# Causal attention in a two-block transformer kernel: GpSimd zeroes the exponentials above the diagonal, and the four diagonal blocks of a head share one bank and one mask

## The chip, the cores and the metric

One core of a Trainium2 chip runs the whole program. The metric is the device time of one execution in microseconds (us). The engines are TensorE (PE in the profile; its weight loads are PEld), VectorE (DVE), ScalarE (ACT), GpSimd (POOL) and SyncE (SP), which here only issues DMAs.

## The reference, cut to what matters

Two transformer blocks over 8 sequences of 512 tokens, 128 wide. The second of its four parts has causal attention with 16 heads of 8 dimensions:

```python
q = (x @ wq).reshape(b, t, HEADS, HEAD_DIM)
k = (x @ wk).reshape(b, t, HEADS, HEAD_DIM)
v = (x @ wv).reshape(b, t, HEADS, HEAD_DIM)
scores = jnp.einsum('bqhd,bkhd->bhqk', q, k)
mask = jnp.arange(t)[:, None] < jnp.arange(t)[None, :]
scores = jnp.where(mask, -jnp.inf, scores)
attn = jax.nn.softmax(scores / np.sqrt(HEAD_DIM), axis=-1)
ctx = jnp.einsum('bhqk,bkhd->bqhd', attn, v).reshape(b, t, EMB)
```

## The kernel before

The program is a row of phases, each a block of its own, with a barrier between them; the change is inside `phase_causal` (L615) alone. An earlier phase has written q and k of every head to DRAM as stacks of 48 rows (the float32 values split into bfloat16 terms), and v with a column of ones. The phase works on NI = 32 groups of four heads. A group is two pairs (p = 0, 1), and a pair is two heads (e = 0, 1), which lie on partitions 0 and 64 up.

Scores are made twice. **By queries** (`row_tiles`, L747): for each of the four query blocks b, both heads' scores against keys 0 to (b+1)*128 go into one of two PSUM tiles `ps_rows` of two banks, and four small matmuls (`mask`, L738) add -1e30 above the diagonal of the last block, two per head: an identity half as weights, a mask half as moving data. DVE reduces each such tile to the row maxima (`maxima`, L870). **By keys** (`key_tiles`, L765): with keys on the partitions, six fills per pair (head e, key blocks c = (0), (1, 3), (2)) go through three PSUM banks `ps_keys`, each again with mask matmuls on its diagonal blocks, two to a block; the maxima come in as two more rows of the contraction. ACT takes the exponential of each fill into `probs` (`exponentials`, L841). **Sums** (L777): 20 matmuls per pair multiply `probs` by v into `ps_out`; ACT copies `ps_out` to `osb` once per group (`take`, L849).

The maxima's way: the eight row tiles of group n+3 are made in step n; once the maxima of group n+2 are read, PE turns them (`turn_maxima`, L760) in step n, DVE splits them in two bfloat16 rows `mrow` (`split_maxima`, L876), and SP writes these into q by four DMAs (`load_maxima`, L686). `key_tiles` of a group wait for them (`m_loaded`).

The order of the work is written out by hand, and each engine runs its own in order. PE per pair (`step`, L789): key fill 3, rows 0, key fill 4, rows 1, (turn, in pair 0), key fill 5, rows 2, key fill 0 of the next pair, rows 3, key fills 1 and 2 of the next pair, then it waits for all six exponentials of this pair and does the sums. DVE does the maxima and the split; GpSimd does nothing in this phase. SP's order per group (`step`, L701), 17 DMAs in all:

```python
sp.wait_ge(m_split, n + 3)
load_maxima(sp, (s + 2) % SLOTS)            # 4 DMAs
if left >= FIRST:
    load(sp, n + FIRST, (s + FIRST) % SLOTS)  # 5 DMAs
sp.wait_ge(out_sb, n + 2)
# then 8 stores of osb (L713)
```

Ahead of the steps, the row tiles of groups 0, 1 and 2 are made (the prologue). The steps are a loop of 8 groups run three times and 8 more written out, of which the last five load nothing, the last three make no row tiles.

Of the kernel before, what the change touches and what calls it, by code (L numbers as in the profile page):

```python
# [614 lines left out]
def phase_causal(nc, sems, q_stacks, k_stacks, v9_in, mask_in, maskT_in, ident_in, ctx_out):  # L615

    SCALE = DH ** -0.5
    ROWS = 64  # L620
# [8 lines left out]
    FIRST = 5  # L629
    ROUNDS = NI // SLOTS  # L630
    LOADS = 16 * 5
    STORES = 16 * 2 * NT
    with ExitStack() as ctx:
# [11 lines left out]
        v9 = sb("v9", [P, SLOTS, NT, G * VW])  # L645
        halves32 = sb("halves32", [P, 6, P])
        halves = sb("halves", [P, 6, P], BF16)
        ident = sb("ident", [P, P])
        zeros = sb("zeros", [P, 512], BF16)
        mx = sb("mx", [P, 2, G * NT])  # L650
        mrow = sb("mrow", [G * NT, 2, 2, P], BF16)
# [4 lines left out]
        ps_out = bank("ps_out", [P, 512])  # L656
        one_low, one_high, mask_low, mask_high, maskT_low, maskT_high = range(6)

# [42 lines left out]
        def _(sp):  # L701
# [37 lines left out]
        def _(pe):  # L739
            def mask(out, e, low, high, low_cols, high_cols):  # L740

                at = slice(ROWS * e, ROWS * e + ROWS)
                for one, what, (lo, hi) in ((one_low, low, low_cols), (one_high, high, high_cols)):
                    last = pe.matmul(out[:, lo:hi], halves[at, one, :], halves[at, what, lo:hi], start=False,  # L744
                                     stop=(one == one_high), skip_group_check=True)
                return last

            def row_tiles(n, s, p, b):

                ps = ps_rows[b % 2]  # L750
                pe.wait_ge(max_read, 2 * NT * n + NT * p + b + 1)
                for e in range(2):
                    at = slice(ROWS * e, ROWS * e + SK)
                    pe.matmul(ps[:, e, 0:(b + 1) * P], q[at, s, p, b * P:(b + 1) * P], k[at, s, p, 0:(b + 1) * P],  # L754
                              start=True, stop=False, skip_group_check=True)
                for e in range(2):
                    last = mask(ps[:, e, b * P:(b + 1) * P], e, mask_low, mask_high, (0, P), (ROWS, P))
                last.then_inc(rows_ps, 1)

            def turn_maxima(n, s):  # L760

                pe.wait_ge(max_read, 2 * NT * (n + 1) + 2)
                pe.transpose(ps_out[0:G * NT, 0:P], mx[:, s % 2, :], ident[:, :]).then_inc(m_ps, 1)

            def key_tiles(n, s, p, f):  # L765

                e, c = FILLS[f]
                ps = ps_keys[f % BANKS]
                at = slice(ROWS * e, ROWS * e + SK + 2)
                pe.wait_ge(exp_done, NF * (2 * n + p) + f + 1)  # L770
                to = 0
                for j in KEYS[c]:
                    pe.matmul(ps[:, to:to + WIDTH[j]], k[at, s, p, j * P:(j + 1) * P], q[at, s, p, j * P:L],  # L773
                              start=True, stop=False, skip_group_check=True)
# [16 lines left out]
            def step(it, s, left):  # L791
# [4 lines left out]
                for p in range(2):  # L796
# [23 lines left out]

            pe.wait_ge(consts, 16 * 13)
            pe.wait_ge(preset, 4)
            pe.matmul(ps_out[:, :], zeros[:, 0:P], zeros[:, :], start=True, stop=True)
            for n in range(AHEAD):
                pe.wait_ge(loaded[n], LOADS)
                for p in range(2):
                    for b in range(NT):
                        row_tiles(n, n, p, b)
# [11 lines left out]
        def _(act):  # L840
# [26 lines left out]
            take(NI - 1, SLOTS - 1, NI // 2 - 1)  # L867

        @block.vector
        def _(dve):  # L870
            def maxima(n, s, p, b):
                dve.wait_ge(rows_ps, 2 * NT * n + NT * p + b + 1)
                dve.tensor_reduce(mx[:, s % 2, :].rearrange("i (e m) -> i m e", e=2)[:, NT * p + b, :],  # L873
                                  ps_rows[b % 2][:, :, 0:(b + 1) * P], AX_X, ALU.max).then_inc(max_read, 1)

# [7 lines left out]
            def step(it, s, left):  # L883
                n = SLOTS * it + s
                for p in range(2):
                    for b in range(NT):
                        if left >= AHEAD:
                            maxima(n + AHEAD, s + AHEAD, p, b)
                        if p == 0 and b == 1 and left >= 2:
                            split_maxima(n + 2, s + 2)  # L890

            for half in range(2):
                dve.memset(k[ROWS * half + 32:ROWS * half + ROWS, :, :, :], -1.0).then_inc(preset, 1)
            dve.memset(zeros[:, :].bitcast(F32), 0.0).then_inc(preset, 1)
            dve.wait_ge(consts, 16 * 13)
# [3 lines left out]
            for n in range(AHEAD):  # L899
                for p in range(2):  # L900
                    for b in range(NT):
                        maxima(n, n, p, b)
                if n < 2:
                    split_maxima(n, n)
# [1264 lines left out]
```

## Time and profile before

| | |
|---|---|
| median of 3 runs | 2327.81 us (2321.74 to 2329.93) |
| the profiled execution's own time | 2317.44 us |
| its span | 2315.8 us |
| mean granted TensorE clock | 0.822 of full speed |
| causal phase, first DMA to last store issued | 276.0 to 635.6 us |

The profile is of one execution. Shares of busy time: PE 70%, PEld 48%, DVE 61%, ACT 47%, POOL 15%. These are means over phases with different limits, so the argument reads the stretch of the causal phase. Engine names with a q at the end (SPq) are the engine's own queue issuing DMAs; such time is not in the busy shares.

### The profile page before, as it was taken

How to read it: one execution, taken by the hardware profiler on the slowest of the kernel's cores; microseconds unless marked ns; L12 is line 12 of the kernel's file. 1: busy time of each engine (PE TensorE's matmuls, PEld its weight loads, DVE VectorE, ACT ScalarE, POOL GpSimd, SP SyncE). 2: the span in 40 equal slices, each digit the busy share in tenths (PEclk: the TensorE clock that was granted, in tenths of full speed). 3: DMA queues.
4: the chain of work that ended last, by engine and by line, in shares of the span. 5: the costliest groups of instructions: out<-in, count | busy, mean ns of one | idle time of the engine just before them, and what ended most of it. 6: DMA issues, size and time to landing. Idle time of an engine off the chain costs nothing. (4 is left out here: it accounts for less than half of the span.)

```text
span 2315.8 us, 56802 instructions
## 1 busy us (share of the span) xinstructions
PE 1621.8 (70%) x20395; PEld 1101.1 (48%) x20583; DVE 1417.5 (61%) x3148; ACT 1099.5 (47%) x2028; POOL 358.5 (15%) x346
## 2 busy tenths in 40 slices
PE   5434278888724887888553688878787888878537
PEld 2212146666523666666322365555555555555423
DVE  4763376666366877777431376666666666666646
ACT  3332235656602443344242476666666666666303
POOL 1322200000043444444321000000000000000013
PEclk8766668999956998888875699989898889899859
DMA  1115522222155121111188999989999989999441
GB/s 37 41 41 182 181 62 60 51 60 58 31 163 172 46 87 51 60 50 50 52 263 223 318 358 360 344 316 352 318 367 315 368 305 362 320 362 343 157 148 55
DMA packets 220945, 433.41 MB, mean 187 GB/s; under 512 B 54736, under 2 KB 116080, under 8 KB 211280
## 3 DMA queue, kind: packets, MB, share of 16 engines
q1 hardware_dynamic: 202928, 263.61, 37.4%
q10 hardware_dynamic: 12672, 152.05, 15.9%
q0 software_dynamic: 5088, 14.16, 2.1%
q8 instruction: 181, 2.97, 0.6%
q14 instruction: 76, 0.62, 0.1%
HBM read 225.93 MB, written 203.55 MB: 185 GB/s over the span
## 5 line engine op out<-in xcount | busy, mean ns | idle before, releaser
L2043 DVE CUSTOM_DVE_ANT_0 r_shifted<-r_ps_ac,r_shifted 128x512 f32<-128x512 f32 x512 | 352.2, 688 | 324.0 <-PE r_ps_ac L1920 168.1
L2009 ACT ACTIVATE r_probs<-r_ps_keys 128x512 f32<-128x512 f32 x512 | 309.1, 604 | 275.9 <-PE r_ps_keys L1927 228.1
L1927 PE MATMUL r_ps_keys<-r_ident,r_shifted 128*128 128x128 f32 x2048 | 337.5, 290 | 63.0 <-issue 18.7
L1988 ACT ACTIVATE r_wide<-r_ps_wide 128x512 f32<-128x512 f32 (+1 forms) x576 | 328.8, 590 | 77.6 <-PE r_ps_wide L1911 76.7
L1927 PEld LDWEIGHTS r_ps_keys<-r_ident,r_shifted 128*128 128x128 f32 x2048 | 275.1, 150 | 64.9 <-issue 16.5
L1911 PE MATMUL r_ps_wide<-r_r,r_qv 48*32 48x96 bf16 (+12 forms) x6144 | 238.5, 258 | 58.8 <-issue 44.5
L2051 DVE TENSOR_SCALAR r_shifted<-r_shifted,r_mx 128x512 f32<-128x512 f32 x512 | 249.2, 487 | 18.3
L873 DVE TENSOR_REDUCE c_mx<-c_ps_rows 128x2 f32<-128x256 f32 (+3 forms) x256 | 198.0, 817 | 101.7 <-PE c_ps_rows L744 101.0
L846 ACT ACTIVATE c_probs<-c_ps_keys 128x512 f32<-128x512 f32 (+1 forms) x384 | 180.5, 530 | 141.8 <-PE c_ps_keys L744 138.4
L1248 POOL TENSOR_TENSOR e_gu_half<-e_weighed,e_gu_half 128x1024 fp32r<-128x1024 f32 x64 | 155.6, 2433 | 198.6 <-ACT e_gu_half L1383 198.0
L1911 PEld LDWEIGHTS r_ps_wide<-r_r,r_qv 48*32 48x32 bf16 x6144 | 103.4, 95 | 165.3 <-issue 164.1
L1938 PE MATMUL r_ps_out<-r_probs,r_v 128*9 128x128 f32 x4096 | 152.7, 287 | 25.4 <-issue 22.8
L1377 ACT ACTIVATE e_silu<-e_ps_a 128x1024 f32<-128x1024 f32 x64 | 65.8, 1028 | 220.0 <-PE e_ps_a L1308 192.5
L773 PE MATMUL c_ps_keys<-c_q,c_k 50*128 50x512 bf16 (+3 forms) x512 | 127.6, 321 | 42.9 <-DMA c_q<-c_mrow 25.0
L1920 PE MATMUL r_ps_ac<-r_k,r_qu 128*128 128x512 bf16 x325 | 134.8, 415 | 28.1 <-issue 27.6
L124 POOL MEMSET n_norm_consts<- 128x4 f32 x1 | 0.1, 101 | 947.3 <-POOLq L1751 947.3
L1466 DVE TENSOR_TENSOR e_weighed<-e_gu,e_weight_all 128x1024 f32<-128x1024 f32 x64 | 142.3, 2223 | 7.2 <-POOL e_gu_half L1248 0.5
L754 PE MATMUL c_ps_rows<-c_k,c_q 48*128 48x128 bf16 (+3 forms) x512 | 103.1, 332 | 48.0 <-DMA c_v<-v 40.0
L1938 PEld LDWEIGHTS r_ps_out<-r_probs,r_v 128*9 128x9 f32 x4096 | 104.5, 94 | 56.0 <-issue 40.5
L1324 PE MATMUL e_ps_o<-e_gu_half,e_w_half 128*128 128x512 f32 x384 | 120.7, 457 | 8.7 <-POOL e_gu_half L1248 8.7
L1308 PE MATMUL e_ps_b<-e_hT_half,e_w_half 128*128 128x512 f32 x384 | 107.8, 418 | 17.3 <-DVE e_gu L1459 16.8
L1459 DVE TENSOR_TENSOR e_gu<-e_silu,e_ps_b 128x1024 f32<-128x1024 f32 x64 | 77.8, 1215 | 67.0 <-PE e_ps_b L1308 66.4
(200 smaller groups left out, 2452.9 us busy)
## 6 DMA issues: line engine op xcount, KB each, us to landing
skew<-r_wide ACTq DMA_DIRECT2D x64, 2224.0 KB, 11.8
r_shifted<-skew SPq DMA_DIRECT2D x64, 2048.0 KB, 17.2
e_weight_all<-weights SPq DMA_DIRECT2D x8, 2048.0 KB, 7.1
stack<-d_part SPq DMA_DIRECT2D x96, 128.0 KB, 2.7
stack<-b_part SPq DMA_DIRECT2D x48, 128.0 KB, 3.5
stack<-b_part POOLq DMA_DIRECT2D x48, 128.0 KB, 3.6
c_q<-stack SPq DMA_DIRECT2D x64, 96.0 KB, 2.2
c_k<-stack SPq DMA_DIRECT2D x64, 96.0 KB, 2.2
```

The source lines that it names most:

```text
L846: act.activation(probs[:, p, e, at:at + width], ps_keys[f % BANKS][:, 0:width], ACT.Exp, scale=SCALE)\
L873: dve.tensor_reduce(mx[:, s % 2, :].rearrange("i (e m) -> i m e", e=2)[:, NT * p + b, :], ps_rows[b % 2][:, :, 0:(b + 1) * P], AX_X, ALU.m ...
L1248: pool.tensor_tensor(gu_halves[1][:, e % 4, :, :], weighed[:, e % 2, :, :], gu_halves[0][:, e % 4, :, :], ALU.subtract).then_inc(gu_low, 1)
L1466: dve.tensor_tensor(weighed[:, e % 2, :, :], gu[:, e % 2, :, :], weight_all[:, s, e, :].unsqueeze(1).broadcast_to([P, KH, L]), ALU.mult)\
L1911: last = pe.matmul(ps[Q * a:Q * a + Q, frm - lo:to - lo], qv[rows, h, q0 + one:q0 + one + Q], r[rows, g // 2, h, at:at + to - frm], start= ...
L1920: pe.matmul(ps_ac[u % 2][:, :], qu[:, s, h, b * P:(b + 1) * P], k[:, s, h, :], start=True, stop=True)\
L1927: last = pe.transpose(ps_keys[u % 2][:, j * P:(j + 1) * P], shifted[:, s, u, j * P:(j + 1) * P], ident[:, :])
L1938: last = pe.matmul(ps_out[Q * b:Q * b + VW, h * P:(h + 1) * P], v9[:, s, j, h * VW:(h + 1) * VW], probs[:, h % 2, j, b * P:(b + 1) * P], s ...
L1988: act.activation(wide[:, s, c, lo:hi], ps_wide[bk % BANKS][:, 0:hi - lo], ACT.Copy).then_inc(wide_sb, 1)
L2009: act.activation(probs[:, h % 2, :, b * P:(b + 1) * P], ps_keys[u % 2][:, :].rearrange("p (j i) -> p j i", j=NT), ACT.Exp, scale=SCALE).th ...
L2043: dve.tensor_tensor_reduce(out=shifted[:, s, u, :], in0=ps_ac[u % 2][:, :], in1=shifted[:, s, u, :], scale=1.0, scalar=LOWEST, op0=ALU.add ...
L2051: dve.tensor_scalar(shifted[:, s, u, :], shifted[:, s, u, :], mx[:, u:u + 1], None, ALU.subtract).then_inc(s_ready, 1)
```

## The change

By queries, a pair's tiles become three fills instead of four: fill 0 holds the four diagonal blocks of both heads, four blocks side by side in a bank per head, and four mask matmuls (two per head, each over all four blocks) mask them together; fill 1 holds the blocks left of the diagonal of query blocks 3 and 1, fill 2 those of block 2. Their maxima go to `mx_on` and `mx_off`, and DVE joins the two once per group (`join_maxima`); PE's turn waits for that. The join stands at the end of DVE's step, for the group three ahead. By keys, no mask is added; after the two exponentials of a c GpSimd puts zeros above the diagonal in `probs` with `affine_select`, one instruction per key block over both heads (128 x 256 elements): four per pair. PE's sums wait for `selected` instead of for the exponentials. The four DMAs of the transposed mask are gone.

```diff
--- before.py
+++ after.py
@@ phase_causal: constants, tiles, semaphores
+    ROW_FILLS = (tuple((b, b, b + 1) for b in range(NT)), ((3, 0, 3), (1, 0, 1)), ((2, 0, 2),))
+    NR = len(ROW_FILLS)
+    LOWEST = -3.0e38
...
-        halves32 = sb("halves32", [P, 6, P])
-        halves = sb("halves", [P, 6, P], BF16)
+        halves32 = sb("halves32", [P, 4, P])
+        halves = sb("halves", [P, 4, P], BF16)
+        mx_on = sb("mx_on", [P, 2, G * NT])
+        mx_off = sb("mx_off", [P, 2, G * NT])
...
+        max_ready = sem("max_ready")
+        selected = sem("selected")
+        fills_seen = sem("fills_seen")
@@ sync
-            for c, src in enumerate((ident_in, mask_in, maskT_in)):
+            for c, src in enumerate((ident_in, mask_in)):
@@ tensor
-            def mask(out, e, low, high, low_cols, high_cols):
...
-            def row_tiles(n, s, p, b):
...
+            def row_tiles(n, s, p, t):
+                ps = ps_rows[(NR * p + t) % 2]
+                pe.wait_ge(max_read, 2 * NR * n + NR * p + t + 1)
+                to = 0
+                for i, (b, lo, hi) in enumerate(ROW_FILLS[t]):
+                    width = (hi - lo) * P
+                    for e in range(2):
+                        at = slice(ROWS * e, ROWS * e + SK)
+                        last = pe.matmul(ps[:, e, to:to + width], q[at, s, p, b * P:(b + 1) * P],
+                                         k[at, s, p, lo * P:hi * P], start=(t > 0 or i == 0), stop=(t > 0),
+                                         skip_group_check=True)
+                    to += width
+                if t == 0:
+                    for one, what, lo in ((one_low, mask_low, 0), (one_high, mask_high, ROWS)):
+                        for e in range(2):
+                            at = slice(ROWS * e, ROWS * e + ROWS)
+                            last = pe.matmul(ps[:, e, :].rearrange("i (b j) -> i b j", b=NT)[:, :, lo:P],
+                                             halves[at, one, :],
+                                             halves[at, what, lo:P].unsqueeze(1).broadcast_to([ROWS, NT, P - lo]),
+                                             start=False, stop=(one == one_high), skip_group_check=True)
                 last.then_inc(rows_ps, 1)
 
             def turn_maxima(n, s):
-                pe.wait_ge(max_read, 2 * NT * (n + 1) + 2)
+                pe.wait_ge(max_ready, n + 1)
...
-                    pe.matmul(ps[:, to:to + WIDTH[j]], k[at, s, p, j * P:(j + 1) * P], q[at, s, p, j * P:L],
-                              start=True, stop=False, skip_group_check=True)
-                    last = mask(ps[:, to:to + P], e, maskT_low, maskT_high, (0, ROWS), (0, P))
+                    last = pe.matmul(ps[:, to:to + WIDTH[j]], k[at, s, p, j * P:(j + 1) * P], q[at, s, p, j * P:L],
+                                     start=True, stop=True, skip_group_check=True)
@@ tensor, step
-                        if left >= AHEAD:
+                        if b < NR and left >= AHEAD:
                             row_tiles(n + AHEAD, s3, p, b)
...
-                    pe.wait_ge(exp_done, NF * (2 * n + p + 1) + BANKS)
+                    pe.wait_ge(selected, 3 * (2 * n + p + 1))
@@ new block
+        @block.gpsimd
+        def _(pool):
+            def keep(n, p, c):
+                pool.wait_ge(exp_done, NF * (2 * n + p) + 2 * c + 2 + BANKS)
+                pool.sem_inc(fills_seen, 1)
+                for j in KEYS[c]:
+                    blocks = probs[:, p, :, OFF[j]:OFF[j] + P]
+                    last = pool.affine_select(blocks, blocks, [[0, 2], [1, P]], ALU.is_ge, zero, base=0,
+                                              channel_multiplier=-1)
+                last.then_inc(selected, 1)
...
@@ vector
-            def maxima(n, s, p, b):
...
+            def maxima(n, s, p, t):
+                dve.wait_ge(rows_ps, 2 * NR * n + NR * p + t + 1)
+                ps = ps_rows[(NR * p + t) % 2]
+                on, off = (m[:, s % 2, :].rearrange("i (e m) -> i e m", e=2) for m in (mx_on, mx_off))
+                if t == 0:
+                    dve.tensor_reduce(on[:, :, NT * p:NT * p + NT], ps[:, :, :].rearrange("i e (b j) -> i e b j", b=NT),
+                                      AX_X, ALU.max).then_inc(max_read, 1)
+                else:
+                    at = 0
+                    for b, lo, hi in ROW_FILLS[t]:
+                        width = (hi - lo) * P
+                        last = dve.tensor_reduce(off[:, :, NT * p + b], ps[:, :, at:at + width], AX_X, ALU.max)
+                        at += width
+                    last.then_inc(max_read, 1)
+
+            def join_maxima(n, s):
+                dve.wait_ge(max_read, 2 * NR * (n + 1) + 2)
+                dve.tensor_tensor(mx[:, s % 2, :], mx_on[:, s % 2, :], mx_off[:, s % 2, :], ALU.max)\
+                    .then_inc(max_ready, 1)
...
+            dve.memset(mx_off[:, :, :], LOWEST).then_inc(preset, 1)
+            dve.wait_ge(preset, 5)
...
+                join_maxima(n, n)
```

## Rows read from the trace of the kernel before

**Rows 1.** SyncE's queue from 512 to 532 us: start, us, what, xcount

```profile
512.93 2.75 SPq L690 DMA_DIRECT2D c_q<-c_mrow  x4
...
518.78 3.63 SPq L713 DMA_DIRECT2D sums<-c_osb  x8
522.47 2.70 SPq L690 DMA_DIRECT2D c_q<-c_mrow  x4
```

**Rows 2.** The same queue, the maxima's DMAs of groups 1 and 27

```profile
335.73 2.74 SPq L690 DMA_DIRECT2D c_q<-c_mrow  x4
...
600.78 2.68 SPq L690 DMA_DIRECT2D c_q<-c_mrow  x4
```

**Rows 3.** Waits of SyncE's queue, 336 to 600 us: total, times, longest

```profile
SPq L690 <- DVE c_mrow L880: 2.5, 5, 0.6
```

**Rows 4.** Waits of the engines, 336 to 600 us: total, times, longest

```profile
PEld c_ps_keys L773 <- issue: 38.0, 36, 3.2
...
PE c_ps_keys L773 <- DMA c_q<-c_mrow: 23.0, 15, 2.6
```

**Rows 5.** ScalarE's timeline, 428 to 442 us, full clock

```profile
428.94 0.60 ACT L853 ACTIVATE c_osb<-c_ps_out 128x512 f32<-128x512 f32 x1 [1.92 <-PE c_ps_out L785]
...
433.49 1.15 ACT L846 ACTIVATE c_probs<-c_ps_keys 128x512 f32<-128x512 f32 x3 [0.84 <-PE c_ps_keys L744]
434.88 1.25 ACT L846 ACTIVATE c_probs<-c_ps_keys 128x512 f32<-128x512 f32 x2 [0.24 <-PE c_ps_keys L744]
436.92 0.60 ACT L853 ACTIVATE c_osb<-c_ps_out 128x512 f32<-128x512 f32 x1 [0.79 <-PE c_ps_out L785]
```

**Rows 6.** TensorE's sums in the same stretch

```profile
435.58 1.28 PE L785 MATMUL c_ps_out<-c_probs,c_v 128*9 128x128 f32 x40
```

**Rows 7.** Stretches: us, PE, PEld, DVE, ACT, POOL busy, granted clock, DMA

```profile
336.00:600.00 264.00, 223.39 (x4693) 167.36 (x4695) 174.17 (x265) 163.28 (x345) 0.00 (x0) 0.92 0.23 57
298.00:319.00 21.00, 13.51 (x146) 6.61 (x144) 18.24 (x27) 0.00 (x0) 0.00 (x0) 0.50 0.34 84
```

**Rows 8.** Groups of instructions, the mask matmuls on the key tiles

```profile
L744 PE MATMUL c_ps_keys<-c_halves 64*128 64x64 bf16 (+1 forms) x1024 | 102.7, 211 | 0.0
```

**Rows 9.** ScalarE by shape, 293 to 632 us

```profile
L846 ACT ACTIVATE c_probs<-c_ps_keys 128x512 f32<-128x512 f32 x256 | 143.9, 597 | 140.6 <-PE c_ps_keys L744 137.6
L846 ACT ACTIVATE c_probs<-c_ps_keys 128x256 f32<-128x256 f32 x128 | 43.9, 394 | 1.2 <-PE c_ps_keys L744 0.8
```

**Rows 10.** GpSimd by shape

```profile
L1018 POOL TENSOR_TENSOR m_xb<-m_x,m_bo 128x512 f32<-128x512 f32 x8 | 10.1, 1260 | 5.1 <-DMA m_x<-x 5.1
...
L116 POOL TENSOR_TENSOR a_norm_var_eps<-a_norm_mv,a_norm_consts 128x4 f32<-128x4 f32 x24 | 4.8, 199 | 121.4 <-DVE a_norm_mv L111 121.4
...
L510 POOL MEMSET b_v<- 128x1152 f32 x1 | 1.1, 1057 | 0.0
```

**Rows 11.** GpSimd's first instruction of any length in the execution

```profile
8.12 1.26 POOL L247 TENSOR_TENSOR a_xb<-a_x,a_bfc 128x512 f32<-128x512 f32 x1 [7.11 <-DMA a_x<-in_L_attn_x_dram]
```

**Rows 12.** VectorE's row maxima: ns min/median/max

```profile
L873 DVE TENSOR_REDUCE c_mx<-c_ps_rows x256: 402/815/1227, 298.2 to 607.2; 128x2 f32<-128x256 f32 x64, 128x2 f32<-128x768 f32 x64
```

**Rows 13.** TensorE in the prologue, one row tile and the next

```profile
317.03 0.40 PE L754 MATMUL c_ps_rows<-c_k,c_q 48*128 48x256 bf16 x2 [0.68 <-DVE c_mx L873]
...
317.40 0.51 PE L754 MATMUL c_ps_rows<-c_k,c_q 48*128 48x384 bf16 x2
```

**Rows 14.** VectorE's timeline in the prologue

```profile
307.09 2.42 DVE L873 TENSOR_REDUCE c_mx<-c_ps_rows 128x2 f32<-128x768 f32 x3 [0.17 <-PE c_ps_rows L744]
309.84 2.79 DVE L873 TENSOR_REDUCE c_mx<-c_ps_rows 128x2 f32<-128x512 f32 x3 [0.33 <-PE c_ps_rows L744]
```

**Rows 15.** VectorE, a product of 32 columns elsewhere, standing in for the join

```profile
L1440 DVE TENSOR_TENSOR e_weight<-e_hot 128x32 f32<-128x32 f32 x8 | 1.5, 192 | 0.3
```

**Rows 16.** ScalarE's timeline of the last groups

```profile
622.12 2.31 ACT L846 ACTIVATE c_probs<-c_ps_keys 128x512 f32<-128x512 f32 x5 [0.72 <-PE c_ps_keys L744]
625.16 0.60 ACT L853 ACTIVATE c_osb<-c_ps_out 128x512 f32<-128x512 f32 x1 [0.73 <-PE c_ps_out L785]
```

More of the change, by code:

```diff
@@ L656, in phase_causal @@
         ps_out = bank("ps_out", [P, 512])
-        one_low, one_high, mask_low, mask_high, maskT_low, maskT_high = range(6)
+        one_low, one_high, mask_low, mask_high = range(4)
         consts = sem("consts")
@@ L739, in _ @@
         def _(pe):
-            def mask(out, e, low, high, low_cols, high_cols):
[L742 to L746, printed above, removed]
-            def row_tiles(n, s, p, b):
[L750 to L754, printed above, removed]
-                              start=True, stop=False, skip_group_check=True)
-                for e in range(2):
-                    last = mask(ps[:, e, b * P:(b + 1) * P], e, mask_low, mask_high, (0, P), (ROWS, P))
+            def row_tiles(n, s, p, t):
[18 more added lines that the diff above has]
+                                             start=False, stop=(one == one_high), skip_group_check=True)
@@ L772, in key_tiles @@
                 for j in KEYS[c]:
-                    pe.matmul(ps[:, to:to + WIDTH[j]], k[at, s, p, j * P:(j + 1) * P], q[at, s, p, j * P:L],
-                              start=True, stop=False, skip_group_check=True)
-                    last = mask(ps[:, to:to + P], e, maskT_low, maskT_high, (0, ROWS), (0, P))
+                    last = pe.matmul(ps[:, to:to + WIDTH[j]], k[at, s, p, j * P:(j + 1) * P], q[at, s, p, j * P:L],
+                                     start=True, stop=True, skip_group_check=True)
                     to += WIDTH[j]
@@ L819, in step @@
                     sums(n, s, p)
-            pe.wait_ge(consts, 16 * 13)
-            pe.wait_ge(preset, 4)
+            pe.wait_ge(consts, 16 * 9)
+            pe.wait_ge(preset, 5)
             pe.matmul(ps_out[:, :], zeros[:, 0:P], zeros[:, :], start=True, stop=True)
@@ L826, in _ @@
                 for p in range(2):
-                    for b in range(NT):
-                        row_tiles(n, n, p, b)
+                    for t in range(NR):
+                        row_tiles(n, n, p, t)
                 if n < 2:
@@ L867, in _, with step @@
             take(NI - 1, SLOTS - 1, NI // 2 - 1)
+        @block.gpsimd
[8 more added lines that the diff above has]
+                last.then_inc(selected, 1)
+            def step(it, s, left):
+                n = SLOTS * it + s
+                for p in range(2):
+                    for c in range(len(KEYS)):
+                        keep(n, p, c)
+            zero = pool.to_reg(0.0)
+            steps(step, pool)
         @block.vector
         def _(dve):
-            def maxima(n, s, p, b):
-                dve.wait_ge(rows_ps, 2 * NT * n + NT * p + b + 1)
-                dve.tensor_reduce(mx[:, s % 2, :].rearrange("i (e m) -> i m e", e=2)[:, NT * p + b, :],
-                                  ps_rows[b % 2][:, :, 0:(b + 1) * P], AX_X, ALU.max).then_inc(max_read, 1)
+            def maxima(n, s, p, t):
[16 more added lines that the diff above has]
+                    .then_inc(max_ready, 1)
             def split_maxima(n, s):
@@ L886, in step @@
                     for b in range(NT):
-                        if left >= AHEAD:
+                        if b < NR and left >= AHEAD:
                             maxima(n + AHEAD, s + AHEAD, p, b)
@@ L890, in step @@
                             split_maxima(n + 2, s + 2)
+                if left >= AHEAD:
+                    join_maxima(n + AHEAD, s + AHEAD)
             for half in range(2):
@@ L894, in _ @@
             dve.memset(zeros[:, :].bitcast(F32), 0.0).then_inc(preset, 1)
-            dve.wait_ge(consts, 16 * 13)
+            dve.memset(mx_off[:, :, :], LOWEST).then_inc(preset, 1)
+            dve.wait_ge(consts, 16 * 9)
             dve.tensor_copy(halves[:, :, :], halves32[:, :, :]).then_inc(preset, 1)
@@ L898, in _ @@
             dve.sem_inc(pair_done, 2)
+            dve.wait_ge(preset, 5)
             for n in range(AHEAD):
+                if n == 2:
+                    dve.wait_ge(m_ps, 1)
                 for p in range(2):
-                    for b in range(NT):
-                        maxima(n, n, p, b)
+                    for t in range(NR):
+                        maxima(n, n, p, t)
+                join_maxima(n, n)
                 if n < 2:
```

## The prediction, written before the change was run

> **What bounds the phase now.** The phase ends when its last stores are out, so I looked for the engine whose own work fills each step, queue by queue. First the timeline of SyncE's queue: the seventeen DMAs of one group follow each other without a gap, and the next group's begin 522.47 - 512.93 = 9.54 us later [rows 1]. From group 1 to group 27 there are 26 such steps, from 335.73 to 600.78, a mean of 10.19 us [rows 2]; the excess over 9.54 is DMA issues that run long and pauses at the ends of the loop. Then the waits of that queue: over those 264 us it waited 2.5 us in all for a compute engine [rows 3]. The engines' own waits are the mirror image: TensorE stood before key tiles for 38.0 us with no releaser named and for 23.0 us on the maxima's DMAs, which SyncE issues [rows 4]. So in 26 of 32 groups the compute engines wait for SyncE's issuing.
>
> What the engines would need by themselves is read where nothing outside holds them. Between two copies of ScalarE lie 436.92 - 428.94 = 7.98 us [rows 5]. In that group ScalarE's last exponential of the pair ends at 433.49 + 1.15 = 434.64, TensorE's sums begin at 435.58 and take 1.28 us [rows 6], and the copy starts at 436.92. So 0.94 us pass from last exponential to sums: TensorE is still making the next pair's key tiles. The clock was 0.92 of full in this stretch, and half in the prologue (0.50), where VectorE is busy for 18.24 of 21 us and sets the pace [rows 7]. The phase thus has three parts: prologue and group 0 (VectorE, then the compute chain), 26 groups on SyncE's queue, and the last five groups, in which SyncE no longer loads and the compute chain sets the pace again.
>
> **Part 1: the mask matmuls by keys go.** 1024 matmuls of 211 ns, 102.7 us of busy time, overlapping others [rows 8]. In the 26 middle groups this is worth nothing: the cover is SyncE's 9.54 us against 7.98. If that cover were gone, the gap before the next pair's first exponential (0.24 us, [rows 5]) would be what they hold up, 64 times, 15 us. In group 0 at half clock and in the last groups I count a little, below.
>
> **Part 2: GpSimd's selects come onto the path.** Per pair four selects of 256 elements. GpSimd does nothing else here, so its queue has only these; SyncE issues no DMA more or less in a step. Behind the wait for them stand the sums and everything TensorE does after. The trace has no select. From below: a write of 1152 elements takes 1.057 us, which at 0.92 ns an element with a fixed 0.1 makes 0.33 us. From above: two inputs of 512 elements take 1.260 us and of 4 elements 0.199, so 2.09 ns an element, 0.73 us for 256 [rows 10]. A select reads one input and writes one output, between the two; I take d = 0.5 us and keep 0.33 to 0.73. A compare in software could put it above either; that is the first rival.
>
> The delay S from last exponential to sums: the last two exponentials take 2 x 0.394 = 0.79 us [rows 9], the two selects of (1, 3) start as they do, and the last select follows: S = 3d - 0.79 + 0.15, the 0.15 an estimate for two handoffs (sums to copy took 0.06). At d = 0.5 that is 0.86 us, under the 0.94 already spent there, so the pace stays 7.98. Above it the pace is 7.98 + 2 (S - 0.94) = 4.82 + 6d: 9.2 at 0.73, still inside SyncE's 9.54, which is met at d = 0.79, and the mean 10.19 at 0.9. GpSimd's own load of 8d per group would fill 9.54 us only at 1.2.
>
> The first GpSimd instruction of any length in this execution took 1.26 us, the same as its equals later [rows 10, 11]; by that row a first select costs nothing extra. The Trainium skill, "GPSIMD Engine Reference", section 2.1, says that the first call to a freshly loaded kernel library pays some 6 us with nothing visible in the profile. By the page the sum below would be 6 us more; by the row it is not, and a select may or may not be resident code. No row here shows it either way.
>
> **Part 3: three row fills for four.** The maxima read the same 2560 elements a pair in four instructions, of 256 to 1024 elements as before, 402 to 1227 ns [rows 12]: no change, whether merged into one instruction or not. What changes is the prologue. Fill 0 has 8 matmuls of 128 columns and 4 masks, 2560 columns together. Before, a row tile of 512 + 384 columns took 317.40 - 317.03 = 0.37 us at half clock [rows 13], so fill 0 takes 2560/896 x 0.37 = 1.06 us, and about 0.3 more until VectorE can start. VectorE covers it with the last maxima of the pair before (512 elements, 0.68 us between 402 at 256 and 1227 at 1024), leaving 0.7 us idle; before, the idle was 0.17 + 0.33 = 0.50 per pair [rows 14]. That is 0.2 x 5 = 1.0 us for five pairs, and about 0.9 for the first, which has no cover. The joins: one of 16 columns per group; 32 columns took 0.192 us [rows 15], with a handoff 0.3. Two lie ahead of the first groups' keys: 0.6. Prologue: +2.5 us. In the steps the join stands at the end of VectorE's step, a whole step before TensorE's turn needs it, so it is free; so is row fill 0, whose maxima (1.23 us) may hold row fill 2 by some 0.3 us, inside SyncE's cover.
>
> **Part 4: start and end.** Four mask DMAs fewer and one tiny memset are hidden: SyncE waits for VectorE's memsets of k there. Group 0 at half clock: the masks that go are worth about -1 us. The last five groups: there the sums began sooner after the last exponential. Of the five exponentials from 622.12 the first three are the pair's last; three such took 1.15 us [rows 5], so they end at 623.27, and the copy came at 625.16, after 1.89 us; with the selects it comes after 0.86 + 1.28 + 0.07 = 2.21, so +0.32 twice a group, +3 us. Against it stands the 0.72 us that ScalarE waits for a masked key tile [rows 16], some 0.2 shorter each time, -2. Together +1.
>
> **Sum.** 0 in the middle, +2.5 - 1 + 1 = +2.5 us on the profiled execution's own 2317.4, so 2319.9. The median of the runs shown is 2327.8, 10 us above the profiled one; I give the forecast on the median's scale: 2330.3 us. About 0.3%, 7 us, is what a measurement of this kernel can tell from no change.
>
> **Rivals.**
>
> *The selects are slow (slower, chance 0.21).* Place: between last exponential and sums. It decides in two steps: above d = 0.65 the six groups not covered by SyncE lose (4.82 + 3.9 - 7.98) x 6 = 4.4 us, which with the 2.5 is 7; above 0.79 the 26 others begin to lose. At d = 1.0 the pace is 10.82: against 9.54 to 10.19 that is 16 to 33 us for the 26, and 2.84 x 6 = 17 for the rest; with the prologue about +44, 2372 us. At 1.26, the row of two inputs at 512, about +95, 2423. For it: software compare and pattern. Against: both rows per element give less.
>
> *The compute chain counts after all (faster, chance 0.14).* If SyncE's long issues come from something the compute engines cause, or TensorE at half clock after each pause sets more of the 10.19 than the waits show, the masks' absence pays: 0.24 us for each of 64 pairs, -15 us, 2315 with the prologue's cost left in. Against it: 2.5 us of wait in 264 [rows 3].
>
> *A one-time stall at the first select (slower, chance 0.05).* It stands before the first sums, in group 0, where no queue covers it, so it passes through whole: a stall of 4.5 us makes 2335, where "no change" ends. The row of the first GpSimd instruction speaks against. By the 6 us of the Trainium skill, "GPSIMD Engine Reference", section 2.1, it would be 2336 us.
>
> A falling clock is no separate case: if TensorE, with less to do, waited longer and fell from 2.4 to 1.2 GHz more often, its steps would lengthen into SyncE's cover, the wait would shrink and with it the reason to fall.
>
> **How the numbers follow.** Forecast 0.60, within 2324 to 2337. Faster by over 0.3%: 0.14. Slower by over 0.3%: 0.21 + 0.05 = 0.26. Within: 0.60. The range reaches down to 2318, half way into the faster case, and up to 2350, which takes in d up to 0.85 (6 groups x 1.94 + 26 x 0.2 + 2.5 = 19 us) and the stall.
>
> **What would show it.** SyncE's step still near 9.5, mean 10.2, waiting for nobody; TensorE's waits for the maxima's DMAs as large or larger; selects of 0.33 to 0.73 us; the gap from last exponential to sums about 0.9; the prologue 2 to 3 us longer. I am wrong if SyncE's queue waits for out_sb or the split in the middle groups, if the steps' mean moves by more than 0.25 us, if a select takes over 0.65, or if the first sums come over 4 us after their exponentials.

## The result and the profile after

Median 2357.5 us (2344.6 to 2358.0, 4 runs) against 2328.9 for the kernel before: 1.2% by the medians; the ratio is 1.0111, 95% interval 1.0065 to 1.0156. The change makes the kernel slower by more than 0.3%, and the forecast of no change, with 2318 to 2350 us as its range, was wrong. The profiled execution took 2357.6 us; that of the kernel before, 2317.4, lay 11 us below its median. From the page of the changed kernel, the span and the busy time of the engines:

```profile
span 2356.0 us, 54556 instructions
...
PE 1615.6 (69%) x18987; PEld 1077.8 (46%) x19175; DVE 1419.8 (60%) x3181; ACT 1097.5 (47%) x2028; POOL 459.4 (20%) x602
```

The causal phase, from its first DMA to the first of the next phase, grew from 276.04 to 637.11 (361.1 us) to 274.89 to 671.47 (396.6 us). ScalarE's copies of `ps_out` cut it into its parts. The copy ahead of group 0, those of groups 0 and 27, and the last, in the kernel before:

```profile
320.74 0.60 ACT L853 ACTIVATE c_osb<-c_ps_out 128x512 f32<-128x512 f32 x1
...
330.82 0.60 ACT L853 ACTIVATE c_osb<-c_ps_out 128x512 f32<-128x512 f32 x1 [0.82 <-PE c_ps_out L785]
...
598.56 0.60 ACT L853 ACTIVATE c_osb<-c_ps_out 128x512 f32<-128x512 f32 x1 [0.73 <-PE c_ps_out L785]
...
632.20 0.60 ACT L853 ACTIVATE c_osb<-c_ps_out 128x512 f32<-128x512 f32 x1 [1.40 <-PE c_ps_out L785]
```

In the changed kernel the same four (322.33, 335.79, 626.56, 666.02), the copy of group 28 (636.04), and an exponential after a long wait (622.50):

```profile
322.33 0.60 ACT L865 ACTIVATE c_osb<-c_ps_out 128x512 f32<-128x512 f32 x1
...
335.79 0.60 ACT L865 ACTIVATE c_osb<-c_ps_out 128x512 f32<-128x512 f32 x1 [1.71 <-PE c_ps_out L797]
...
622.50 0.60 ACT L858 ACTIVATE c_probs<-c_ps_keys 128x512 f32<-128x512 f32 x1 [2.62 <-PE c_ps_keys L786]
...
626.56 0.60 ACT L865 ACTIVATE c_osb<-c_ps_out 128x512 f32<-128x512 f32 x1 [0.31 <-PE c_ps_out L797]
...
636.04 0.60 ACT L865 ACTIVATE c_osb<-c_ps_out 128x512 f32<-128x512 f32 x1 [0.31 <-PE c_ps_out L797]
...
666.02 0.60 ACT L865 ACTIVATE c_osb<-c_ps_out 128x512 f32<-128x512 f32 x1 [3.18 <-PE c_ps_out L797]
```

| part | before | after | difference | forecast |
|---|---|---|---|---|
| start of the phase to the first copy (prologue) | 44.70 | 47.44 | +2.7 | +2.5 |
| group 0 | 10.08 | 13.46 | +3.4 | -1 |
| groups 1 to 27 | 267.74 | 290.77 | +23.0 | 0 |
| last four groups | 33.64 | 39.46 | +5.8 | +1 (for the last five) |
| last copy to the next phase | 4.91 | 5.45 | +0.5 | 0 |

Of the 23.0 us, 7.4 stand in the two steps in which the loop of eight groups starts anew (16.14 and 16.29 us against 13.43 and 11.65), the rest in the other 25. Here is what the middle looks like. The waits of SyncE's queue from 336 to 600 us, which answer to [rows 3], and the engines' waits for VectorE, which answer to [rows 4]:

```profile
SPq L723 <- ACT c_osb L865: 16.4, 14, 4.0
SPq L700 <- DVE c_mrow L929: 1.4, 2, 1.1
```

```profile
PEld c_ps_rows L759 <- DVE c_mx_on L909: 49.2, 49, 1.2
...
PE c_ps_rows L759 <- DVE c_mx_on L909: 38.8, 49, 1.0
PE c_ps_out L797 <- DVE c_mrow L929: 28.7, 25, 1.3
```

SyncE, which had waited 2.5 us for a compute engine, now waits 17.8, nearly all for ScalarE's copy, and TensorE no longer waits for the maxima's DMAs. It waits for VectorE instead: before the third row fill of each pair, whose bank is that of the first fill, and before the sums for `mrow`, the split maxima. SyncE's queue against [rows 1]:

```profile
528.59 2.76 SPq L700 DMA_DIRECT2D c_q<-c_mrow  x4
531.62 0.87 SPq L690 DMA_DIRECT2D c_q<-stack  x2
...
534.55 3.58 SPq L723 DMA_DIRECT2D sums<-c_osb  x8
538.19 2.71 SPq L700 DMA_DIRECT2D c_q<-c_mrow  x4
541.16 0.86 SPq L690 DMA_DIRECT2D c_q<-stack  x2
...
545.42 3.58 SPq L723 DMA_DIRECT2D sums<-c_osb  x8
549.05 2.73 SPq L700 DMA_DIRECT2D c_q<-c_mrow  x4
```

One step takes 538.19 - 528.59 = 9.60 us, the next 549.05 - 538.19 = 10.86: in the second the load ends and the stores begin only at 545.42, when the copy is there. The mean over steps 1 to 27 is 290.77 / 27 = 10.77. The copy is late because the sums of the group's first pair are. VectorE's timeline shows why. The first line is the end of the split in the group of that late copy, the others are the next group, in the same order:

```profile
537.20 0.28 DVE L929 TENSOR_TENSOR c_mrow<-c_ps_out,c_mrow 16x128 bf16<-16x128 f32 x1
...
545.51 1.23 DVE L909 TENSOR_REDUCE c_mx_on<-c_ps_rows 128x8 f32<-128x1024 f32 x1 [0.89 <-PE c_ps_rows L767]
546.65 1.28 DVE L915 TENSOR_REDUCE c_mx_off<-c_ps_rows 128x2 f32<-128x768 f32 x2
547.84 0.27 DVE L927 CAST c_mrow<-c_ps_out 16x128 bf16<-16x128 f32 x1
548.15 0.28 DVE L929 TENSOR_TENSOR c_mrow<-c_ps_out,c_mrow 16x128 bf16<-16x128 f32 x1
548.36 0.67 DVE L915 TENSOR_REDUCE c_mx_off<-c_ps_rows 128x2 f32<-128x512 f32 x1
```

The maxima of the diagonal fill (1.23 us), then those of fill 1 (1.28), and only then the cast and the subtraction that split group n+2's maxima, done at 548.43. In the kernel before, 1.02 us of maxima (256 and 512 elements) stand ahead of the same split:

```profile
521.42 1.02 DVE L873 TENSOR_REDUCE c_mx<-c_ps_rows 128x2 f32<-128x256 f32 x2 [0.79 <-PE c_ps_rows L744]
522.36 0.27 DVE L878 CAST c_mrow<-c_ps_out 16x128 bf16<-16x128 f32 x1
522.66 0.28 DVE L880 TENSOR_TENSOR c_mrow<-c_ps_out,c_mrow 16x128 bf16<-16x128 f32 x1
```

TensorE in the changed kernel, in the same stretch as the first of these two views:

```profile
537.73 2.32 PE L797 MATMUL c_ps_out<-c_probs,c_v 128*9 128x128 f32 x40 [1.17 <-DVE c_mrow L929]
...
546.79 0.28 PE L759 MATMUL c_ps_rows<-c_k,c_q 48*128 48x256 bf16 x2 [0.68 <-DVE c_mx_on L909]
...
548.83 1.28 PE L797 MATMUL c_ps_out<-c_probs,c_v 128*9 128x128 f32 x40 [1.33 <-DVE c_mrow L929]
```

The third row fill waited 0.68 us for the bank of the first, and the sums of the group's first pair 1.33 us for the split, to 548.83. In the group before, that of the late copy, the split was done at 537.48, the sums began at 537.73 after 1.17 us of waiting, and took 2.32 us, against 1.28: from 537.0 to 540.2 the granted clock was 0.58, so for the most part 1.2 GHz. ScalarE sits idle behind such sums: 2.62 us before 622.50, in another of these groups. At full clock the pace between copies is 636.04 - 626.56 = 9.48 us, where it was 7.98 [rows 5]. The selects, and the stretches of the middle and of the last groups (the last three numbers are the granted clock, DMA's share and GB/s):

```profile
L889 POOL TENSOR_SCALAR_AFFINE_SELECT c_probs<-c_probs 128x256 f32<-128x256 f32 x256 | 99.9, 411 | 295.7 <-ACT c_probs L858 294.7
```

```profile
336.00:600.00 264.00, 188.10 (x3234) 130.31 (x3234) 163.78 (x270) 149.83 (x320) 76.68 (x196) 0.88 0.21 53
640.00:665.00 25.00, 20.04 (x238) 9.68 (x232) 0.00 (x0) 13.02 (x29) 7.28 (x19) 0.50 0.03 8
```

### The profile page after: what moved, and what is told of

The parts are those of the page before. It is cut to its first block and busy times, and to the rows that moved or that the text cites. A ratio compares the mean times of both kernels' runs of the same rounds, so it can differ in the third digit from the quotient of the medians.

```text
span 2356.0 us, 54556 instructions
## 1 busy us (share of the span) xinstructions
PE 1615.6 (69%) x18987; PEld 1077.8 (46%) x19175; DVE 1419.8 (60%) x3181; ACT 1097.5 (47%) x2028; POOL 459.4 (20%) x602
## 5 line engine op out<-in xcount | busy, mean ns | idle before, releaser
L1967 PE MATMUL r_ps_wide<-r_r,r_qv 48*32 48x64 bf16 (+12 forms) x6144 | 244.3, 260 | 49.2 <-issue 38.3
L759 PE MATMUL c_ps_rows<-c_k,c_q 48*128 48x128 bf16 (+2 forms) x896 | 99.1, 272 | 94.9 <-DVE c_mx_on L909 51.3
L889 POOL TENSOR_SCALAR_AFFINE_SELECT c_probs<-c_probs 128x256 f32<-128x256 f32 x256 | 99.9, 411 | 295.7 <-ACT c_probs L858 294.7
L909 DVE TENSOR_REDUCE c_mx_on<-c_ps_rows 128x8 f32<-128x1024 f32 x64 | 78.4, 1225 | 126.4 <-PE c_ps_rows L767 126.4
L1976 PEld LDWEIGHTS r_ps_ac<-r_k,r_qu 128*128 128x128 bf16 x512 | 49.5, 97 | 178.1 <-issue 118.2
L797 PE MATMUL c_ps_out<-c_probs,c_v 128*9 128x128 f32 x2560 | 106.2, 325 | 35.8 <-DVE c_mrow L929 32.9
L915 DVE TENSOR_REDUCE c_mx_off<-c_ps_rows 128x2 f32<-128x768 f32 (+2 forms) x192 | 122.3, 681 | 0.0
## 6 DMA issues: line engine op xcount, KB each, us to landing
skew<-r_wide ACTq DMA_DIRECT2D x64, 2224.0 KB, 11.9
```

Source lines behind the costliest of these rows:

```text
L1967: last = pe.matmul(ps[Q * a:Q * a + Q, frm - lo:to - lo], qv[rows, h, q0 + one:q0 + one + Q], r[rows, g // 2, h, at:at + to - frm], start= ...
L1976: pe.matmul(ps_ac[u % 2][:, :], qu[:, s, h, b * P:(b + 1) * P], k[:, s, h, :], start=True, stop=True)\
```

## The experiments

Times are medians, with the ratio to the kernel before on the same chip and its 95% interval. The phase and its last four groups are read in one profiled execution each. For the two halves that execution was not a typical one: 2351.4 us with the rows half and 2347.2 with the keys half, 18 and 17 above their medians.

| run | us | ratio | phase | of it the last four groups |
|---|---|---|---|---|
| the kernel before | 2327.4 to 2331.6 | 1 | 361.1 | 33.6 |
| the change, again | 2350.2 | 1.009 (1.0065 to 1.0116) | 401.7 | 37.3 |
| rows only | 2333.2 | 1.002 (0.9997 to 1.0043) | 389.4 | 33.5 |
| keys only | 2330.4 | 1.0003 (0.9976 to 1.0029) | 368.8 | 40.9 |
| the change, split earlier | 2316.0 | 0.9954 (0.9931 to 0.9976) | 372.0 | 40.7 |
| the change, no selects | 2340.8 | 1.0064 (1.0026 to 1.0102) | 391.6 | 31.6 |
| the change, diagonal fill last | 2315.5 | 0.9941 (0.9905 to 0.9978) | 362.1 | 36.7 |
| both orders | 2317.9 | 0.9945 (0.9916 to 0.9974) | 364.8 | 37.0 |
| before, loads on GpSimd's queue | 2286.3 | 0.9818 (0.9782 to 0.9855) | 316.0 | 30.1 |
| both orders, loads on GpSimd's queue | 2310.4 | 0.991 (0.9883 to 0.9936) | 356.0 | 34.5 |

Theory A was that the merged diagonal fill is the cause, through VectorE's order; theory B that the selects are.

**The two halves alone.** The rows half keeps the mask matmuls by keys and has no select; the keys half keeps the row tiles.

```diff
 # rows only: the changed kernel with
-                    pe.wait_ge(selected, 3 * (2 * n + p + 1))
+                    pe.wait_ge(exp_done, NF * (2 * n + p + 1) + BANKS)
 # keys only: the kernel before with
-                    last = mask(ps[:, to:to + P], e, maskT_low, maskT_high, (0, ROWS), (0, P))
-                    pe.wait_ge(exp_done, NF * (2 * n + p + 1) + BANKS)
+                    pe.wait_ge(selected, 3 * (2 * n + p + 1))
```

> The change by queries alone: three row fills with the four diagonal blocks in one bank, the maxima joined; by keys the mask matmuls stay, no select, the sums wait for the exponentials as before. Theory A (the merged fill is the cause: its maxima take 1.23 us before VectorE gives a bank back, so TensorE stands before the third row fill, and the split of the maxima comes after 2.6 us of maxima instead of 1.1, so the first sums of each group wait for it): as slow as the whole change or slower, 2350 to 2370 us, with some 1 us of wait before the third row fill of each pair and 1.3 us before the first sums of a group. Theory B (the selects are the cause: the sums come later after the last exponential): within 5 us of the kernel before, 2324 to 2334.

> The change by keys alone: no mask matmuls on the key tiles, GpSimd zeroes the blocks above the diagonal, the sums wait for it; the row tiles and their maxima stay as before. Theory A (merged row fill): within 5 us of the kernel before or faster, 2318 to 2333 us, because SyncE's queue still takes 9.5 us per group and the selects hide. Theory B (selects): the 25 to 30 us of the whole change are here, 2350 to 2360 us.

By time neither half is slow, and theory A's first number, 2350 to 2370 us, was missed. By the phase it holds: it is 28 us longer with the rows half (389.4) and 8 us longer with the keys half (368.8), and of these 8, 7 are in the last groups. In the rows-only kernel the steps take 10.0 to 10.2 us each, in the keys-only kernel the undisturbed ones 7.94 and 8.02, as before. So the middle's loss belongs to the rows half. The waits from 336 to 600 us in the rows-only kernel:

```profile
PE c_ps_rows L765 <- DVE c_mx_on L895: 34.6, 47, 0.9
...
PE c_ps_out L804 <- ACT c_probs L865: 19.9, 22, 1.1
```

The wait for the first fill's bank is there as expected, the 1.3 us for the split is not: here the first sums wait for the exponentials, whose key tiles stand on TensorE behind the held-up third row fill. The middle took 290.53 us at a granted clock of 0.95, as long as in the whole change at 0.88. In this kernel, which keeps the mask matmuls, the steps are longer than SyncE's 9.54 even at full clock. That the time grew by only 6 us is taken up below.

**The split moved forward.**

```diff
 # TensorE's step and VectorE's step
-                        if p == 0 and b == 1 and left >= 2:
+                        if p == 0 and b == 0 and left >= 2:
```

> The whole change, but TensorE's turn of the maxima and VectorE's split of them come after the first row fill of a group's step instead of after the second. Theory A: the split is done some 1.3 us sooner, the first sums of a group wait for it by less than 0.3 us instead of 1.33, the full-clock pace falls from 9.48 to about 8.2 us, SyncE's queue bounds again, and most of the loss goes: 2328 to 2340 us. Theory B (selects): no change, 2350 to 2360 us.

2316.0 us: 34 to 41 below the change, 12 below the range expected, and below the kernel before. VectorE's timeline of a group, TensorE's sums of it, and the waits of SyncE's queue from 336 to 600 us:

```profile
351.57 1.22 DVE L909 TENSOR_REDUCE c_mx_on<-c_ps_rows 128x8 f32<-128x1024 f32 x1 [0.89 <-PE c_ps_rows L767]
352.71 0.27 DVE L927 CAST c_mrow<-c_ps_out 16x128 bf16<-16x128 f32 x1
353.02 0.28 DVE L929 TENSOR_TENSOR c_mrow<-c_ps_out,c_mrow 16x128 bf16<-16x128 f32 x1
353.22 1.87 DVE L915 TENSOR_REDUCE c_mx_off<-c_ps_rows 128x2 f32<-128x768 f32 x3
```

```profile
353.82 1.28 PE L797 MATMUL c_ps_out<-c_probs,c_v 128*9 128x128 f32 x40 [0.25 <-POOL c_probs L889]
```

```profile
SPq L700 <- DVE c_mrow L929: 1.3, 3, 0.6
```

The split now stands behind 1.2 us of maxima, the sums wait 0.25 us, for a select, and SyncE waits for next to nothing: its queue bounds again. The copies stand 8.47 us apart in undisturbed steps, so of the 1.5 us that the step had grown the late split was 1.0. The middle is back at 268.1 us; the phase stays 11 us longer than before by its prologue and its last groups.

**The selects left out.** The wait of the sums is for the exponentials, and the part above the diagonal stays in.

> The whole change without GpSimd's selects and their wait: the exponentials above the diagonal stay in (this part of the causal mask is left out), the sums wait for the last exponential. So far the change was 29 us slower, its two halves alone 6 and 3 us, and with the split moved forward 11 us faster than before. Theory A (VectorE's order of the merged fill and the split holds the first sums of a group): the selects are hidden behind that wait, so the time stays within 5 us of the change, 2350 to 2360 us, and the wait of the first sums for the split stays at some 1.3 us. Theory B (the selects add to it): 10 us or more faster than the change, below 2347 us.

2340.8 us is below 2347, as theory B had it, and 9 us below the change on the same chip; the wait for the split stayed, as theory A had it. Each held in part. The middle steps are unchanged, mostly 9.4 and 11.0 in turn, and so is the wait for the split:

```profile
PE c_ps_out L795 <- DVE c_mrow L906: 26.0, 23, 1.2
```

What the selects cost is in the last groups: 31.6 us here, 39.5 and 37.3 in the change's two profiles. There the change (the stretch shown above), the keys-only kernel, this one and the kernel before show, in stretches of 25 us that do not hold quite the same groups:

```profile
612.00:637.00 25.00, 19.85 (x243) 9.77 (x247) 0.00 (x0) 13.89 (x31) 7.72 (x21) 0.52 0.04 9
```

```profile
632.00:657.00 25.00, 19.01 (x351) 11.09 (x351) 4.36 (x9) 19.15 (x43) 0.00 (x0) 0.96 0.05 12
```

```profile
607.00:632.00 25.00, 20.79 (x426) 14.56 (x422) 1.98 (x4) 17.56 (x39) 0.00 (x0) 0.95 0.05 12
```

With the selects TensorE runs at half clock here (0.50, 0.52; 1.2 GHz) and a group takes 10.2 us; without them at 0.96, 2.4 GHz but for a little, and a group takes 7.01. But the selects alone do not decide the clock. In the second profile of the same changed kernel the last group but one, selects and all, ran at full clock:

```profile
652.38:660.31 7.93, 5.46 (x98) 3.01 (x96) 0.00 (x0) 5.90 (x13) 3.07 (x8) 1.00 0.05 11
```

7.93 us for that group, against 7.54 in the kernel before: at full clock the change by keys, masks gone and selects added, costs 0.4 us a group, and the rest is the clock. In all nine profiles with selects the last group ran at 0.81 or less. Of the eight without, six ran it at full clock; the kernel before with two unused tiles (below) had 0.66 and 0.67 in its last two groups, and 39.8 us for the last four. So the lower clock goes with the selects far more often than not; what decides it in one execution is not shown. Both theories hold, each in its own part: the order of VectorE in the middle, the selects at the end.

**The diagonal fill last.**

```diff
+    ORDER = (2, 1, 0)
-            def row_tiles(n, s, p, t):
+            def row_tiles(n, s, p, u):
+                t = ORDER[u]
```

> The whole change with the three row fills in the reverse order: 512, then 768 and 256, then the 1024 elements of the diagonal blocks; the split stays after the second. Theory A: the maxima ahead of the split are 2.0 us instead of 2.6, and the third row fill waits for 0.68 us of maxima instead of 1.23, which other work of TensorE covers; full-clock pace about 8.6 us instead of 9.5, under SyncE's 9.54, so the time is 2310 to 2330 us. Theory B (selects): as the change, 2350 to 2360.

> Reverse order of the row fills and the turn and split after the first of them: only 0.68 us of maxima stand before the split. Theory A: no wait of the sums for the split, no long wait of a row fill, full-clock pace about 8.0 us as in the keys-only kernel. But SyncE's 9.54 us per group bounds, so the time is that of the early split alone or of the keys-only kernel, 2310 to 2333 us, not 41 us below the kernel before. If the pace were what counts, it would be 10 us or more below the early split's 2316.

Both times as theory A had them: 2315.5 and 2317.9. Undisturbed steps are 7.94 to 8.06 us in both, shorter than the 8.6 expected of the first. Two copies of the kernel with the diagonal fill last:

```profile
329.13 0.60 ACT L866 ACTIVATE c_osb<-c_ps_out 128x512 f32<-128x512 f32 x1 [0.46 <-PE c_ps_out L798]
...
337.07 0.60 ACT L866 ACTIVATE c_osb<-c_ps_out 128x512 f32<-128x512 f32 x1 [0.37 <-PE c_ps_out L798]
```

The instructions are those of the change, only their order differs, so the order is the cause of the loss in the middle. Reversing the fills mends it as well as moving the split, and the two together bring no more, since SyncE's queue is the bound either way: from 336 to 600 us it waits for 1.0 and 3.0 us. No mended order makes the phase itself shorter than the 361 of the kernel before. The 11 to 15 us by which the medians of the three mended orders lie below it stand outside the phase.

**The repeats.**

> The changed kernel once more, on the same chip as these three, for its spread and a second profile: 2350 to 2358 us, full-clock steps of 9.5 us alternating with steps of 10.8 in which the first sums run at half clock.

> The kernel before once more, for a second profile: 2322 to 2340 us. If the causal phase is again within 5 us of 361 us, then the 12 us by which the repaired orders beat the kernel before are not in that phase; if it is 370 us or more, the phase varies between executions and the profile of before caught a short one.

> The change with the row fills reversed once more, for a second profile: 2305 to 2325 us, the causal phase within 5 us of 362 us.

2350.2 us with a phase of 401.7; 2327.7 with 361.0; 2319.8 with 363.7. The phase's lengths repeat within some 5 us.

**SyncE's queue relieved.** The loads, those of the prologue too, go to GpSimd's queue with the same wait.

```diff
-                    load(sp, n + FIRST, (s + FIRST) % SLOTS)
+                    pool.wait_ge(m_split, n + 3)
+                    load(pool, n + FIRST, (s + FIRST) % SLOTS)
```

> The kernel before, with the five loads per group of q, k and v issued from GpSimd's queue instead of SyncE's. SyncE's step falls from 9.5 to about 6.3 us. If SyncE's issuing bounded 26 groups of the kernel before, the compute chain takes over at 7.98 us: 26 x (10.19 - 8.2) = some 50 us faster, 2270 to 2285 us, and TensorE no longer waits for the maxima's DMAs. If the compute chain bounded it (its slow-clock stretches), the time moves by less than 10 us. If the DMA engines or software descriptors are slow, the loads come late and it is slower.

2286.3 us, 41 below and 1 above the range expected; the phase is 45 us shorter. Its queue of SyncE, one step, and its waits from 336 to 600 us:

```profile
402.00 2.72 SPq L690 DMA_DIRECT2D c_q<-c_mrow  x4
...
409.95 2.74 SPq L690 DMA_DIRECT2D c_q<-c_mrow  x4
```

```profile
SPq L711 <- ACT c_osb L848: 54.8, 31, 4.8
```

The step is 409.95 - 402.00 = 7.95 us, the compute chain's pace, and SyncE waits 54.8 us for copies (39.2 of them up to 553 us, before the last groups) where it waited for none. This is the direct proof that its issuing bounded the kernel before, and the fastest kernel found. The Trainium skill, "DMA: Bandwidth & Descriptors", section "Issuing engines are not separate DMA queues", says that issuing from several engines saves only the sequencer's time, usually small beside the transfer. For a single DMA the trace agrees: the two loads of q took 0.87 us to issue, and each 2.2 us to land. But seventeen issues follow each other in a step, and their 9.54 us were the bound; taking five away was worth 45 us.

> The change with the row fills reversed and the early split, and with the five loads per group moved from SyncE's queue to GpSimd's, behind the selects of a group's first pair. SyncE's step is then 6.3 us. Theory A: with SyncE out of the way the compute chain counts, and its full-clock pace is 7.94 us as in the kernel before with the same move (2286 us), so about as fast as that one, 2280 to 2290 us, plus up to 7 us where TensorE falls to half clock in the last groups. If the loads hold up the selects (3 us of issuing in front of those of the next pair), the pace is above 8.5 us and it is slower than 2295.

2310.4 us, the slower of the two cases: the undisturbed steps are 8.97 to 9.06 us. The loads stand before the selects of the second pair on GpSimd's queue, and TensorE's sums waited 31.8 us for selects from 336 to 600 us.

**Outside the phase.** From here the question was why the medians moved less than the phase. The relative-attention stage, from the DMA of its identity to the first of the next phase, is the same code in all kernels. It took 934 to 954 us (mean 944.4) in the 7 profiles without the rows half, and 919 to 934 (mean 926.7) in the 10 with it. The ranges meet at 934, and both profiles compared above, before and after, lie there.

> The kernel before with one semaphore more in the causal phase that nothing uses. It shifts the numbers of the semaphores of later phases by one, as the row half of the change does. Theory C (the relative-attention stage, untouched by the diff, runs some 17 us shorter by a layout that goes with an odd number of added semaphores): 2308 to 2318 us, causal phase still 361. Theory D (the layout has nothing to do with it): 2325 to 2332 us, as the kernel before.

> The kernel before with the two SBUF tiles of the change (128 x 32 each) added and not used, which shifts the addresses of the tiles behind them in the causal phase. Theory C: 2325 to 2332 us. If the addresses were what matters: 2308 to 2318 us.

> The kernel before with its loads on GpSimd's queue (2286 us) and the one unused semaphore. Theory C: 2268 to 2276 us. Theory D: 2283 to 2290 us.

> The changed kernel with one semaphore more that nothing uses, so four added in all. Theory C: the relative stage loses its gain and the time is 2365 to 2375 us. Theory D: 2345 to 2358 us as before.

2330.7, 2334.4, 2286.6 and 2350.1 us: theory C falls in all three places, and the tiles do nothing either (2 us above the range expected, not below it). Their phases took 362.1, 365.0, 316.4 and 394.4 us. What shortens that stage by some 17 us in the mean stays open. The size of TensorE's code in the causal phase, which the rows half makes smaller, and what the stage finds on its queues were not tried.

## Why the prediction was wrong

**What bounds the kernel before** was right, and the experiment with the loads shows it: 26 groups on SyncE's queue, at 9.54 us and more. **Part 1**, the mask matmuls worth nothing in the middle, was right: with the keys half alone the middle took 268.7 us against 267.7. **Part 2** had the select's duration, 0.41 us measured in 0.33 to 0.73 forecast, and that the middle steps do not feel it. (Its lower end has a slip: 0.92 ns an element and a fixed 0.1 do not make 1.057 us for 1152 elements; 0.83 ns do, which gives 0.31.) **The prologue** was right, +2.7 for +2.5.

**Part 3 failed**, in the sentence that in the steps row fill 0 is free because its maxima "may hold row fill 2 by some 0.3 us, inside SyncE's cover". The wait was 0.68 to 1.0 us. Worse, I followed only who waits for the bank. On VectorE the split of the maxima is queued behind two fills: before they were of 256 and 512 elements, 1.0 us, now of 1024 and 1024, 2.4 us; and TensorE's sums of a group's first pair wait for the split, since it reads `ps_out`, which they overwrite. That wait is in the kernel's code (`m_split`, in `step`) and measured 1.33 us. The four sizes of reduction are the same as before, and so is their busy time; what changed is which of them stand ahead of the split. The full-clock step grew from 7.98 to 9.48 us: moving the split took it to 8.47, reversing the fills to 7.94. At 9.48 the compute chain met SyncE's 9.54, every second step ran longer still, at half clock in part, and the cover on which three terms rested was gone. Two of the prediction's own signs of being wrong came: SyncE waited for `out_sb` in the middle groups, 16.4 us, and its mean step, forecast to stay at 10.19 us, was (630.35 - 340.51) / 26 = 11.15:

```profile
340.51 3.07 SPq L700 DMA_DIRECT2D c_q<-c_mrow  x4
...
630.35 2.64 SPq L700 DMA_DIRECT2D c_q<-c_mrow  x4
```

It is the case of none of my rivals: the slower rival put the price on the selects.

**"A falling clock is no separate case" failed.** The argument was that slower steps shorten TensorE's wait for SyncE. But the new waits are for VectorE and for GpSimd, and TensorE kept them. The changed kernel's steps alternate, one at 9.5 us, one at 10.8 with sums at half clock (groups 26 and 27, between copies: 9.48 us at 1.00, 10.97 at 0.84), and the mean of the granted clock fell from 0.92 to 0.88 in the middle. So here the clock lifts every second step above SyncE's 9.54. The rows-only kernel lost as much at 0.95, its steps being 10.0 to 10.2 us at full clock.

**Part 4 failed at both ends.** Group 0 was forecast at -1 and took +3.4. It runs without SyncE's cover, so the same waits pass through: in two other profiles of the changed kernel, one with an unused semaphore more, it took 11.8 and 11.9 us, with the orders mended 8.6 to 10.5, and before 10.08. The last groups were forecast at +1 and took +5.8: -2.0 in group 28 and +7.9 in the last three, because I priced the select at full clock, where it does cost little (7.93 us for 7.54), and with the selects TensorE fell to half.

**The size.** The phase grew by 35.5 us, in the repeat by 40.6, the medians by 29 and 20. In the mean of the profiles the untouched stage gives 17 us back in kernels with the rows half, for which the trace of before had no sign. The two profiled executions of the result, 40.2 us apart, do not show it: they differ by 1 us in that stage, and beside the causal phase by 7.4 us in the experts' phase, whose code is also the same.

## What to carry to other kernels

When work is merged and split anew, the elements may be the same and the order is not: list what is queued behind each piece on its engine and who waits for that, and try the large one last. A cover is only as good as the pace that it hides; once a change brings the hidden chain to it, every term that was priced at nothing has to be counted again, and at the clock that TensorE then gets. Where one engine only issues DMAs, add up its issues per step: here it was the bound, and a move of five of seventeen to an idle queue gave 1.8%.

## What the runs showed of the hardware

In the changed kernel's last groups TensorE stood at the lower of its two clocks, 20.04 of 25 us busy at 0.50; in the kernel before it was 20.79 of 25 busy at 0.95. Sums that took 1.28 us at full clock took 2.32 at half, so the busy share of a profile does not tell which clock was granted. A select of 128 x 256 float32 takes 0.41 us on GpSimd. Of the one-time stall that the Trainium skill, "GPSIMD Engine Reference", section 2.1, gives for freshly loaded kernels, no run here shows anything: the first select began at 322.69 us, 0.25 us behind its exponentials, and took 0.42, and the longest in nine profiles took 0.45. A stage of 930 us that a diff does not touch differed by 17 us between two sets of kernels, in the means of 7 and 10 profiles.
